# Weight columns in flight, table slots and the order of the heads in a two-layer spectral kernel

## The diff under test

The first nine weight columns go out without a wait: four into the space of table slots not yet used, five into the ring. The slots of tables and heads become 30; 18 tables are made during the mixing, 5 behind it, 10 in the stage after. Heads use three bank pairs until mode 17, one mode behind every second score product. The spectrum is turned before the first head, into a tile of its own. Modes 0 to 17 come before the softmax's result is used, and the next stage makes three modes' heads in its first step and two in each later one. ScalarE weights the spectrum behind the first head's copies, and loads the table of the exponential ahead.

```diff
-SLOTS = 5
+SLOTS, FIRST = 5, 4
-HSLOTS = 27
-EARLY_TABLES, BEHIND_MIX, BEFORE_PROBS = 15, 20, 20
+HSLOTS = 30
+EARLY_TABLES, BEHIND_MIX, BEFORE_PROBS = 18, 23, 18
...
+        def weights_of(j):
+
+            at = EARLY_SLOTS + j * WCOLS if j < FIRST else sum(FRONT[:2]) + (j - FIRST) % SLOTS * WCOLS
+            return bulk[:, at:at + WCOLS]
...
-                    if j >= SLOTS:
+                    if j >= SLOTS + FIRST:
                         sp.wait_ge(mix_ps, j - SLOTS + 1)
...
+        def unit(f, half):
+
+            return (2 * f + half) % 3 if f < BEFORE_PROBS else half
 
         def heads(pe, f):
 
             pe.wait_ge(diag_ready, f + 1)
             for half in range(2):
-                if f >= 1:
-                    pe.wait_ge((h_act, h_dve)[half], f)
-                for r in (2 * half, 2 * half + 1):
+                u = 2 * f + half - (3 if f < BEFORE_PROBS else 2)
+                if u >= 0:
+                    pe.wait_ge((h_act, h_dve)[u % 2], u // 2 + 1)
+                for k, r in enumerate((2 * half, 2 * half + 1)):
...
+                pe.wait_ge(u_sb, CHUNKS)
+                pe.wait_ge(v_sb, CHUNKS)
+                for k in range(FG):
+                    rows = min(P, NS - k * P)
+                    last = nc.tensor.matmul(ps[k // 4][0:rows, (k % 4) * P:(k % 4 + 1) * P], spec_u[:, k * P:k * P + rows], K("ident"),
+                                            start=True, stop=True)
+                last.then_inc(tu_ps, 1)
                 pe.wait_ge(dcs, 1)
-                for f in range(3):
-                    heads(pe, f)
+                pe.wait_ge(tu_sb, 3)
+                heads(pe, 0)
...
-                    if n == TU_AT:
...
-                    if 1 <= n < 12:
-                        heads(pe, n + 2)
-
-                for f in range(14, BEFORE_PROBS):
+                    if n % 2 and n < 16:
+                        heads(pe, (n + 1) // 2)
+
+                for f in range(9, BEFORE_PROBS):
                     heads(pe, f)
...
+                nc.scalar.activation(tiny[:, :], stat[:, 0:1], ACT.Exp, scale=0.0)
...
-            at = BEFORE_PROBS + 2 * m
-            return range(at, min(at + 2, MF))
+            return range(BEFORE_PROBS + 2 * m + (m > 0), min(BEFORE_PROBS + 2 * m + 3, MF))
...
-                    for f in fs[1:2]:
+                    for f in fs[1:]:
                         heads(pe, f)
```

More of the change, by code:

```diff
@@ L240, in build @@
         CONV_AT = LATE_SLOTS + (HSLOTS - EARLY_TABLES - 1) * SLOT
-        WORK_AT, WORK = EARLY_SLOTS + 9 * SLOT, 7456
+        WORK = 7456
+        WORK_AT = EARLY_SLOTS + (EARLY_TABLES + 1) * SLOT - WORK
         bulk = keep("bulk", WORK_AT + WORK)
@@ L247, in build, with arrival @@
         area = bulk[:, CONV_AT + SLOT - 7 * SLOT:]
+        def weights_of(j):
+            at = EARLY_SLOTS + j * WCOLS if j < FIRST else sum(FRONT[:2]) + (j - FIRST) % SLOTS * WCOLS
+            return bulk[:, at:at + WCOLS]
+        def arrival(j):
+            return (j, 1) if j < FIRST else (FIRST + (j - FIRST) % SLOTS, (j - FIRST) // SLOTS + 1)
         def slot(f):
@@ L353, in build @@
         first_in, mixer_in, rest_in, small_in, qk_in, vp_in = (sem(n) for n in ("first_in", "mixer_in", "rest_in", "small_in", "qk_in", "vp_in"))
-        x_in, w_in = sem("x_in", 4), sem("w_in", SLOTS)
+        x_in, w_in = sem("x_in", 4), sem("w_in", SLOTS + FIRST)
         squared, summed, grp_ps, var_ready, root_ready, scaled1 = (
@@ L372, in _ @@
                 for j in range(NF):
-                    s = j % SLOTS
-                    if j >= SLOTS:
+                    if j >= SLOTS + FIRST:
                         sp.wait_ge(mix_ps, j - SLOTS + 1)
                     if j < NF - 1:
-                        sp.dma_start(ring[:, s * WCOLS:(s + 1) * WCOLS], w_d[j, :, :]).then_inc(w_in[s], 16)
+                        sp.dma_start(weights_of(j), w_d[j, :, :]).then_inc(w_in[arrival(j)[0]], 16)
                     else:
@@ L382, in _ @@
                             c = slice(b * WCOLS // SETS, (b + 1) * WCOLS // SETS)
-                            sp.dma_start(ring[:, s * WCOLS + c.start:s * WCOLS + c.stop], w_d[j, :, c]).then_inc(w_in[(j + b) % SLOTS], 16)
-                    if j == SLOTS - 1:
+                            sp.dma_start(weights_of(j)[:, c], w_d[j, :, c]).then_inc(w_in[arrival(j + b)[0]], 16)
+                    if j == SLOTS + FIRST - 1:
                         sp.dma_start(small[:, :], weights[:, 0:qk_base]).then_inc(small_in, 16)
@@ L437, in mix @@
                 def mix(j):
-                    s, bank = j % SLOTS, ps[4 + j % 4]
+                    bank = ps[4 + j % 4]
                     pe.wait_ge(spec_sb, j + 1)
                     if j < NF - 1:
-                        pe.wait_ge(w_in[s], 16 * (j // SLOTS + 1))
+                        pe.wait_ge(w_in[arrival(j)[0]], 16 * arrival(j)[1])
                     if j >= 4:
@@ L446, in mix @@
                         if j == NF - 1:
-                            pe.wait_ge(w_in[(j + b) % SLOTS], 16 * ((j + b) // SLOTS + 1))
+                            pe.wait_ge(w_in[arrival(j + b)[0]], 16 * arrival(j + b)[1])
                         for q in range(Q):
@@ L451, in mix @@
                             last = nc.tensor.matmul(bank[32 * q:32 * q + 32, b * KY * T:(b + 1) * KY * T], operands[:, at:at + 4 * KY],
-                                                    ring[:, s * WCOLS + k * KY * T:s * WCOLS + (k + 1) * KY * T],
+                                                    weights_of(j)[:, k * KY * T:(k + 1) * KY * T],
                                                     start=True, stop=True, tile_position=(0, 32 * q))
@@ L713, in build @@
         scores, work, probs = twin[:, 0:256], twin[:, 256:512], keep("probs", 256)
+        tiny = keep("tiny", 1)
         com, red, vec8 = keep("com", T), keep("red", 16), keep("vec8", 16)
@@ L736, in build @@
         NPROD = len(PRODUCTS)
-        COM_AT, TU_AT = 0, 6
+        COM_AT = 4
         def made_before(n, engine):
@@ L755, in build @@
         FG = (MF + 3) // 4
-        turned_u = spare(2 * NS, FG * P)
-        turned_banks = (ps[4], ps[5], ps[4])
+        turned_u = keep("turned_u", FG * P)
         tu_ps, tu_sb, h_ps, h_act, h_dve, p_ps = (sem("s2_" + n) for n in ("tu_ps", "tu_sb", "h_ps", "h_act", "h_dve", "p_ps"))
+        def unit(f, half):
+            return (2 * f + half) % 3 if f < BEFORE_PROBS else half
         def heads(pe, f):
@@ L763, in heads @@
             for half in range(2):
-                if f >= 1:
-                    pe.wait_ge((h_act, h_dve)[half], f)
-                for r in (2 * half, 2 * half + 1):
+                u = 2 * f + half - (3 if f < BEFORE_PROBS else 2)
+                if u >= 0:
+                    pe.wait_ge((h_act, h_dve)[u % 2], u // 2 + 1)
+                for k, r in enumerate((2 * half, 2 * half + 1)):
                     for q in range(Q):
-                        last = nc.tensor.matmul(ps[r][32 * q:32 * q + 32, 0:256], XU3[32 * r:32 * r + 32, f, :],
+                        last = nc.tensor.matmul(ps[2 * unit(f, half) + k][32 * q:32 * q + 32, 0:256], XU3[32 * r:32 * r + 32, f, :],
                                                 table_of(f)[32 * r:32 * r + 32, 256 * q:256 * q + 256], start=True, stop=True, tile_position=(32 * r, 32 * q))
@@ L775, in copy_heads @@
             copy(slot(f).rearrange("p (n r c) -> p r n c", n=8, r=Q)[:, 2 * half:2 * half + 2],
-                 ps2[half].rearrange("p (r x) -> p r x", r=2)[:, :, 0:256].rearrange("p r (n c) -> p r n c", n=8)).then_inc(done, 1)
+                 ps2[unit(f, half)].rearrange("p (r x) -> p r x", r=2)[:, :, 0:256].rearrange("p r (n c) -> p r n c", n=8)).then_inc(done, 1)
         with nc.Block() as block:
@@ L858, in _ @@
                         nc.tensor.matmul(ps[6][:, 256:256 + T], K("same_img"), com[:, :], start=True, stop=True).then_inc(com_wide, 1)
-                    if 1 <= n < 12:
-                        heads(pe, n + 2)
-                for f in range(14, BEFORE_PROBS):
+                    if n % 2 and n < 16:
+                        heads(pe, (n + 1) // 2)
+                for f in range(9, BEFORE_PROBS):
                     heads(pe, f)
-                pe.wait_ge(tu_sb, 1)
-                nc.tensor.matmul(turned_banks[2][0:T, 0:P], spec_u[:, (FG - 1) * P:NS], K("ident"), start=True, stop=True).then_inc(tu_ps, 1)
                 pe.wait_ge(mix_part, 1)
@@ L897, in _ @@
                 nc.scalar.copy(LU3[0:64, :, :], XU3[0:64, 0:17:2, :]).then_inc(low_copied, 1)
-                nc.scalar.activation(O3[:, 0, :], XU3[:, 0, :], ACT.Copy, scale=K("wt")[:, 0:1])
-                nc.scalar.activation(O3[:, 1:17, :], XU3[:, 1:17, :], ACT.Copy, scale=K("wt")[:, 1:2]).then_inc(weighted, 1)
-                normed(3)
+                act.wait_ge(tu_ps, 1)
+                for k, (lo, hi, rows) in enumerate(((0, BANK, P), (BANK, 2 * BANK, P), (2 * BANK, 9 * P, 32))):
```

(19 more changed lines are left out.)

## What the kernel has to compute

```python
# layer 0: spectral convolution with a dense channel mixing at every mode
x = x + irfft2(einsum('bixy,ioxy->boxy', rfft2(gn(x)), W))          # 32 -> 32 channels, 128 x 65 modes

# layer 1: attention between the 32 channels of an image, then two spectral layers
xn = inorm(gn(x))
k, q = fno(xn, Kcw, Ksw, 64, 64), fno(xn, Qcw, Qsw, 64, 64)         # 32 heads
v = fno(xn, Vcw, Vsw, 128, 128)
p_attn = softmax(q @ k.T / sqrt(64 * 64))                           # 32 x 32 for every head
p = fno(p_attn @ v, Pcw, Psw, 128, 128)                             # heads -> 1
a = inorm(p + gn(x))
m = gelu(fno(inorm(a), m0cw, m0sw)); m = fno(m, m1cw, m1sw)
x = x + inorm(m) + a
```

## The kernel as it stood

| what | value |
|---|---|
| time, median of 3 runs | 495.44 us (494.38 to 500.38) |
| profiled execution | 498.71 us, span of its slowest core 496.9 us |
| busy share of PE, DVE, ACT, POOL | 69%, 65%, 31%, 23% |
| weights: 64 loads of 1 MB | 1,024 KB each, 14.5 us from issue to landing |
| DMA rate in the mixing, 60 to 220 us | 337 to 339 GB/s, busy share 1.00 |
| first score product by VectorE | starts at 285.07 us |
| last score product's matmuls end, of TensorE | 323.28 us |
| first matmul of the stage behind the softmax | 339.22 us |

### Its profile

How to read it: one execution, slowest core, us unless ns; L and a number is a source line. 1 busy time by engine, 2 the same in 40 slices (tenths; PEclk the granted TensorE clock), 3 DMA queues, 4 the chain that set the end, 5 groups by cost and what they waited for, 6 DMA issues and landing times. The chain is left out here.

```text
span 496.9 us, 10322 instructions; the slowest of 8 cores (489.5 to 496.9 us)
## 1 busy us (share of the span) xinstructions
PE 341.5 (69%) x4352; PEld 205.6 (41%) x4352; DVE 321.3 (65%) x624; ACT 154.7 (31%) x409; POOL 113.2 (23%) x63
## 2 busy tenths in 40 slices
PE   0694655465555565567998877967769866797697
PEld 0562322233322232233756633424545543565454
DVE  1675578545898855555246793233796889977882
ACT  2651111111111111110463343562213312253464
POOL 0000000000000099301600062306930006900044
PEclk9997899969999988988997957966969987799899
DMA  8969999999999999996002173001001190000013
GB/s 198 345 225 285 342 342 342 334 336 342 333 342 344 336 344 337 334 326 204 1 1 86 44 159 56 3 3 42 25 22 44 46 169 1 2 1 1 0 40 131
DMA packets 22270, 85.32 MB, mean 172 GB/s; under 512 B 1680, under 2 KB 10000, under 8 KB 13904
## 3 DMA queue, kind: packets, MB, share of 16 engines
q1 hardware_dynamic: 21136, 80.12, 50.2%
q10 hardware_dynamic: 1088, 4.54, 2.8%
HBM read 78.36 MB, written 6.29 MB: 170 GB/s over the span
## 5 line engine op out<-in xcount | busy, mean ns | idle before, releaser
L451 PE MATMUL banks<-bulk 128*32 128x256 f32 x1040 | 78.0, 419 | 84.8 <-issue 46.0
L278 POOL TENSOR_TENSOR bulk<-coef,cst 128x1024 f32<-128x1024 f32 x33 | 64.8, 2008 | 224.0 <-DVE coef L676 172.2
L570 DVE TENSOR_TENSOR twin<-banks,cst 128x512 f32<-128x512 f32 x65 | 44.9, 691 | 67.9 <-PE banks L451 67.4
L517 ACT COPY bulk<-banks 64x128 f32<-64x128 f32 x130 | 35.1, 270 | 164.6 <-PE banks L432 163.8
L451 PEld LDWEIGHTS banks<-bulk 128*32 128x32 f32 x1040 | 33.4, 115 | 111.4 <-issue 58.4
L573 DVE TENSOR_REDUCE mixed<-twin 128x64 f32<-128x512 f32 x65 | 67.1, 1032 | 2.2
L432 PE MATMUL banks<-cst,bulk 128*64 128x128 f32 x520 | 46.4, 303 | 1.0 <-DVE bulk L332 1.0
L768 PE MATMUL banks<-bulk 32*32 32x256 f32 x1056 | 35.7, 456 | 14.4 <-ACT bulk L775 11.4
L432 PEld LDWEIGHTS banks<-cst,bulk 128*64 128x64 f32 x520 | 29.7, 146 | 30.1 <-issue 26.8
L775 ACT COPY bulk<-banks 128x512 f32<-128x512 f32 x53 | 29.3, 589 | 35.1 <-PE banks L768 34.7
L751 POOL TENSOR_TENSOR bulk<-bulk,g_both 128x1024 f32<-128x1024 f32 x7 | 15.6, 2242 | 58.7 <-DVEq L993 41.3
(11 more groups left out here) (329 smaller groups left out, 537.1 us busy)
## 6 DMA issues: line engine op xcount, KB each, us to landing
bulk<-in_w SPq DMA_DIRECT2D x64, 1024.0 KB, 14.5
xs<-in_x SPq DMA_DIRECT2D x4, 512.0 KB, 10.7
g_d<-mixed ACTq DMA_DIRECT2D x4, 512.0 KB, 2.8
mixed<-g_d SPq DMA_DIRECT2D x4, 512.0 KB, 9.3
mix_d<-twin SPq DMA_DIRECT2D x8, 256.0 KB, 2.0
mixed<-mix_d SPq DMA_DIRECT2D x4, 512.0 KB, 9.5
out<-bulk SPq DMA_DIRECT2D x8, 256.0 KB, 2.1
bulk<-in_weights ACTq DMA_DIRECT2D x1, 1120.0 KB, 12.1
```

Source lines behind the costliest of these rows:

```text
L278: return nc.gpsimd.tensor_tensor(table_of(f).rearrange("p (m k) -> p m k", k=KQ), coef[:, f * 2 * NH:(f + 1) * 2 * NH].unsqueeze(2).broadc ...
L451: last = nc.tensor.matmul(bank[32 * q:32 * q + 32, b * KY * T:(b + 1) * KY * T], operands[:, at:at + 4 * KY], ring[:, s * WCOLS + k * KY * ...
L517: last = nc.scalar.copy(x_tiles[rows, j % XTILES, :, f, :], ps[j % 4][rows, 0:2 * PAIRS].rearrange("p (m a) -> p m a", a=2))
L570: tt(t.rearrange("p (s k o) -> p s k o", s=SETS, k=KY), ps[4 + j % 4].rearrange("p (s k o) -> p s k o", s=SETS, k=KY), K("own_ky").unsquee ...
```

## Timing with the edit

The edit saved 3.9% of the run time.

The changed kernel takes 476.08 us (475.94 to 476.79), against 494.91 us of the kernel before in the same runs: ratio 0.9614, 95% interval 0.9586 to 0.9642, 3.9% faster. The profiled execution took 476.02 us; the span of its slowest core is 473.8 us.

The account below looks back on a forecast made before the run. Three places, each with its own limit: DMA bytes in the mixing, in-order TensorE in the scores, VectorE's chain beside late tables. 4.2 + 7.5 + 4 - 1.5 = 14.2 us, so 495.4 becomes 481 us, 8 in 10 between 475 and 489 us.

Parts of the forecast that it names:

- the three places: Weight loads in the mixing, 4.2 us; scores and what follows them, 7.5 us; late tables, 4 us less 1.5 us.
- fewer heads and no turning among the products: Scores, second to last product: 8 heads for 11 (3 x 1.02 us) and no spectrum turning (2.89 us), 6 us less.
- the first head is held back as long as before: Ahead of the scores: the turning moves to where TensorE waits anyway, delaying the first head about as long as before.
- The tail: Last score product to next stage, 16 us: nine heads run there; loading the exponential's table ahead takes 1.5 us off.
- The weights: Mixing, 28 to 34 us: four more columns in flight fill the DMA engines' idle hole, worth 4.2 us on the path.
- The late tables: Late stage: three GpSimd tables fewer are 5.9 us; about 4 us of VectorE's slow stretch comes back.
- two more heads: Late stage: two more heads there cost about 1.5 us.
- The rival: Scores: waits for the spectrum's copies halve the clock, losing 11 us; time about 492 us; within 2% had 0.19.

## Afterwards

### Why the direction was right, and where the sum was not

The kernel gained 18.8 us (494.91 to 476.08 us); 14.2 us were forecast. Each of the three places gave more than forecast, and in the largest the reason given was wrong. That the time still came out near the forecast is in part luck: the scores gained most from the move of a line that the forecast did not price.

**The main cause.** The scores, from the first product to the last one's matmul, went from 37.4 to 26.8 us. More than half of that is one stall taken off the path. In the kernel before, TensorE stood still for about 2.8 us inside a head (2.25 to 3.35 us on the eight cores), and behind that the granted clock was half (0.50), so that a product took 1.08 in place of 0.64 us. The stall fell at the end of four transposing loads of the normed image. With nothing changed in the kernel before but the write that these loads wait for, moved some 12 us earlier, the scores took 29.6 us: 7.9 of the 10.6 us without any part of the change as it was meant. The stretch from the start of the stalled head to the eighth product gave 5.7 us of them (11.5 before, 5.8 us with the write moved). The other 2.2 us came ahead of that head: the same move frees ScalarE, and TensorE's first wait for a head's copies fell from 4.24 to 2.59 us. The whole kernel gained 5.9 us by this move (4.0 to 7.9), measured against the kernel before in the same session. The change did it the other way round: it puts that write behind the first heads' copies (a line that the diff above leaves out), 13.3 us behind the first product's start in place of 1.1 us, the loads run later, and the gap falls behind the last product.

What TensorE waited for can be read from the packets of its instructions. The page of the kernel before lists 34 instruction packets of 16 KB in the queue q8, and 8,704 matmuls and weight loads of TensorE: 256 to a packet. On all eight cores such a packet starts within 1.3 us of the loads' end, and TensorE goes on 1.42 to 1.56 us after that packet's end.

**Step that failed: fewer heads and no turning among the products are 6 us.** With the heads put back in their old places in the changed kernel, the scores took 28.7 us, 1.9 us more, and the kernel 473.1 us, 3 us less than the changed one. With the turning put back among the products as well, in kernels with old places and two bank pairs, the scores went from 37.9 to 35.4 us; 3.3 us of that is an earlier start of the first product's matmuls, so the turning itself cost about 0.8 us (an estimate, with a gap inside both kernels) where 2.89 us were counted. The 1.02 us that I took for a head was mostly the pace of the copies and the bank pairs: its matmuls take 0.74 us. What is left for the rebuilt order and the third bank pair in the scores is the step from 29.6 to 26.8 us.

**Also wrong: the first head is held back as long as before.** The first product's matmuls began 6.9 us behind the first product's start before (291.93 against 285.07 us) and 3.1 us behind it after (280.88 against 277.80 us). With three heads put back ahead of the products in place of one it was 7.0 us again. From there the makers of the products set the pace: VectorE works 25.01 us on its eleven without a wait, and TensorE waits for it. A VectorE product of the kernel after takes 1.21 us where it starts with none of GpSimd's running, and 2.98 us beside one, so this is what limits the scores now.

**The tail, from the last product's matmul to the next stage: 1.5 us were forecast, 0.2 came.** The exponential's table is loaded ahead (no run takes that back, so its own worth is not shown), but nine heads stand there, and the gap now falls among them, with the clock at 0.50 from 309.8 us on. One core without the gap took 12.6 us for the tail, the others 13.9 to 16.8 us. The third bank pair earns its place here: with two pairs in the changed kernel the tail took 19.8 us and the kernel 479.3 us.

**The weights, nine columns in flight in place of five: right, and a little small.** The forecast was the idle time of the DMA engines, 4.2 us. With the four extra columns taken back the mixing took 200.5 in place of 195.8 us and the kernel 480.75 us: 4.7 us.

**The late tables: right mechanism, wrong size.** The forecast for the stage behind the softmax, where GpSimd now makes ten tables in place of thirteen, was 4 us back and 1.5 us for two more heads; the stage gained 4.9 us. With three tables put back there it took 74.8 in place of 69.3 us, and the kernel 482.8 us. The two heads seem to have cost little; no run takes them back, but TensorE has idle time there (busy 16.8 of the 20 us beside the tables). The Trainium skill, SBUF — State Buffer, section "SBUF: two separate sides", says that VectorE and GpSimd share a port pair, which one operation holds to its end while the other is fully blocked, for VectorE's operations with two SBUF inputs against a GpSimd one that reads SBUF. The trace agrees: such an operation takes 1.97 us beside the tables and 0.29 us without.

**The rival.** Half the clock all through the scores, named as the strongest way to no gain, did not come: on the slowest core the granted clock was 0.50 for 6.8 us of them (285.9 to 292.7 us). But the kernel before had more of it, 17.1 us: 10.3 us from 286.3 us on, as TensorE waited for its first heads' copies, and 6.8 us behind the stall. So less half clock is part of the gain, where the rival had it as a loss.

### What to carry to other kernels

Read the gaps of the engine that sets the pace before counting its work: a wait that the profile puts down to nothing, at the same instruction on every core, may hang on the transfers that run just then. Look there for a packet of the engine's instructions that ends shortly before the engine goes on; moving those transfers can be worth more than removing work. When several parts are changed at once, put one back at a time, and look where such a gap fell in each trace before a difference is put down to the part. Count a paced operation by its own matmuls, not by the interval between two of them.

### What was not expected of the hardware

TensorE's instructions can come late when transposing loads run: it stood 2.80 us behind the 29th matmul of a head in the kernel before, 3.85 us in the changed kernel with the old places of the heads, 4.18 us with two bank pairs on top, 0 to 2.2 us with the loads moved earlier. The DMA view of the kernel before, 286 to 306 us, lists beside the loads three packets of a queue of instructions (packets, MB, share of the engines):

```profile
q1 hardware_dynamic: 4160, 2.10, 59.6%
q10 hardware_dynamic: 144, 0.52, 6.5%
q8 instruction: 3, 0.05, 1.2%
```

The same view from 293 to 301.5 us, up to the gap, has none of q8's packets, and from 301.5 to 302 us it has one:

```profile
q1 hardware_dynamic: 3270, 1.65, 119.5%
```

```profile
q1 hardware_dynamic: 64, 0.03, 35.0%
q8 instruction: 1, 0.02, 15.9%
```

That packet starts at 301.59 us, 8.6 us after the one before it, and takes 1.28 us; TensorE goes on at 304.28 us, 1.42 us after its end. On the eight cores this last step is 1.42 to 1.56 us, and in the gaps of 3.85 and 4.18 us it is 1.31 to 1.56 us. With the write moved in the kernel before, the loads of every core run for about 10 us without such a packet, and one starts as they end or up to 1.1 us later. So that the gap hangs on the loads is shown by moving them, and that TensorE goes on once the packet is through by the packets' times.

The Trainium skill, DMA: Bandwidth & Descriptors, section "Queues, rings and completion order", says that each DMA engine takes turns between its queues, a packet at a time. Why the packet of instructions then comes so late stays open, as no trace shows when it was asked for. In the gap of 4.18 us it starts at 304.13 us, 9.4 us after the one before it and 2 us before the loads run out.

The same gap also costs clock: in the kernel before, on its slowest core, the granted clock is 1.00 ahead of it and 0.50 from 303.4 to 310.2 us.
